# ScalarE copies the values ahead of the keys in the attention steps that open a pair of tiles

**Profiler page.** One profiled execution on the slowest core, in us unless ns is written; L12 is line 12 of the kernel. 1 busy time (PEld: TensorE's weight loads), 2 busy tenths in 40 slices (PEclk: granted clock), 3 DMA queues, 4 the chain that ended last, 5 costly groups with the idle time before them and its releaser, 6 DMA issues.

```text
span 1452.6 us, 44643 instructions
## 1 busy us (share of the span) xinstructions
PE 1362.1 (94%) x14991; PEld 1108.7 (76%) x15023; DVE 1094.5 (75%) x3163; ACT 1217.3 (84%) x3935; POOL 1044.2 (72%) x981
## 2 busy tenths in 40 slices
PE   7987899999999999979998999999999999988996
PEld 6975677777777777767886777777777777777885
DVE  5867788888888888865446888888888888865664
ACT  5767899999999999965665999999999999975785
POOL 5878878887887887853223888888788788853675
PEclk9999999999999999988999999999999999987998
DMA  5101111111111111110000211111111111100011
GB/s 160 42 12 38 34 33 44 37 36 38 38 36 33 43 33 40 34 43 5 0 0 19 60 36 33 38 38 40 33 43 33 37 33 43 34 19 1 22 36 58
DMA packets 48072, 51.91 MB, mean 36 GB/s; under 512 B 6189, under 2 KB 32785, under 8 KB 48017
## 3 DMA queue, kind: packets, MB, share of 16 engines
q1 hardware_dynamic: 45280, 48.65, 12.9%
q10 hardware_dynamic: 2736, 2.58, 0.6%
HBM read 9.26 MB, written 4.19 MB: 9 GB/s over the span
## 4 chain that ended last, share of the span: by engine, by line
PE 62%; ACT 22%; issue 6%; DVE 5%; POOL 3%; DMA 1%; ACTq 0%; SPq 0%; POOLq 0%; DVEq 0%
ACT prob L659 13%; PE ps L1499 9%; PE ps L1359 9%; PE ps L1396 9%; PE ps L1371 7%; PE ps L1530 5%; PE ps L1420 5%; PE ps L1469 4%; PE ps L1436 4%; ACT sq L677 3%; ACT kT L699 3%; ACT va L705 2%; PE ps L1388 2%; PE ps L1456 2%; DMA x<-in_x_dram 1%
## 5 line engine op out<-in xcount | busy, mean ns | idle before, releaser
L659 ACT ACTIVATE prob<-ps,smax 128x128 f32<-128x128 f32 x1024 | 364.9, 390 | 2.2 <-DVE smax L1084 2.2
L1090 DVE TENSOR_TENSOR sT<-ps,tab 128x512 f32<-128x512 f32 x512 | 325.9, 678 | 43.2 <-ACT sq L677 39.7
L478 POOL TENSOR_TENSOR prob<-prob,rsum 128x512 f32<-128x512 f32 x256 | 266.3, 1041 | 111.6 <-DVE rsum L1076 111.5
L463 POOL TENSOR_TENSOR qk_sum<-sT 128x1024 f32<-128x1024 f32 x128 | 302.3, 2362 | 51.7 <-DVE sT L1090 50.3
L1359 PE MATMUL ps<-wqkv_hl,hT 128*128 128x512 f32 x1152 | 330.7, 413 | 1.9 <-DVE u L1195 1.1
L471 POOL TENSOR_TENSOR qk_sum<-qk_sum,rn 128x512 f32<-128x512 f32 x256 | 261.7, 1043 | 63.9 <-DVE rn L1136 58.7
L659 ACT ACTIVATION_READ_ACCUMULATOR prob<-ps,smax 128x1 f32 x1024 | 237.1, 232 | 0.0
L1359 PEld LDWEIGHTS ps<-wqkv_hl,hT 128*128 128x128 f32 x1152 | 198.4, 190 | 30.2 <-issue 1.9
L1084 DVE TENSOR_REDUCE smax<-ps 128x4 f32<-128x512 f32 x256 | 174.8, 683 | 55.1 <-PE ps L1396 53.1
L668 ACT ACTIVATE pT<-ps 128x512 f32<-128x512 f32 x256 | 160.2, 626 | 47.9 <-PE ps L1371 47.9
L1371 PE MATMUL ps<-id_f,prob 128*128 128x128 f32 x1024 | 165.6, 285 | 2.9 <-ACT qT L697 1.9
(11 more groups left out here) (175 smaller groups left out, 2503.4 us busy)
## 6 DMA issues: line engine op xcount, KB each, us to landing
vb<-va SPq DMA_DIRECT2D x224, 128.0 KB, 2.2
xpair<-xf SPq DMA_DIRECT2D x64, 128.0 KB, 2.0
x<-in_x_dram SPq DMA_DIRECT2D x16, 256.0 KB, 2.7
out_dram<-x SPq DMA_DIRECT2D x16, 256.0 KB, 2.3
wqkv_s<-in_wqkv_dram SPq DMA_DIRECT2D x1, 768.0 KB, 4.7
wqkv_s<-in_wqkv_dram ACTq DMA_DIRECT2D x1, 768.0 KB, 4.1
w_s<-in_w_dram ACTq DMA_DIRECT2D x2, 341.0 KB
rot_s<-in_rot_dram SPq DMA_DIRECT2D x1, 512.0 KB, 6.2
```

What stands on the lines that cost most here:

```text
L463: nc.gpsimd.tensor_tensor(qk_sum[:, :, :], qk_c[:, :, :], qk_s[:, :, :], ALU.add).then_inc(summed, 1)
L478: nc.gpsimd.tensor_tensor(part, part, rsum[:, a * PAIRS:(a + 1) * PAIRS].unsqueeze(2).to_broadcast([P, PAIRS, P]), ALU.mult).then_inc(pn_r ...
L659: last = nc.scalar.activation(prob[:, j, :], ps[:, 3 + a, i * P:(i + 1) * P], ACT.Exp, bias=smax[:, j:j + 1], accum_out=psum_p[:, j:j + 1])
L1090: return nc.vector.tensor_tensor(dst[:, w, :].rearrange("p a (h d) -> p a h d", d=DH)[:, :, :, to:to + n], ps[:, w, :].rearrange("p a (h d ...
```

**Old kernel.**

| | before |
|---|---|
| median of 3 runs | 1450.78 us (1449.83 to 1451.86) |
| profiled execution's own time | 1454.39 us |
| its span | 1452.6 us |
| TensorE matmuls busy | 1362.1 us (94%) |
| ScalarE busy | 1217.3 us (84%) |
| VectorE busy | 1094.5 us (75%) |
| GpSimd busy | 1044.2 us (72%) |
| mean granted TensorE clock | 0.975 of full speed |

**Task.**

```python
h = shift_token(x)
q, k, v = jnp.split(h @ wqkv, 3, axis=-1)          # 8 heads of 64
q, k = l2norm(q) * qs, l2norm(k) * ksc
q, k = rotary_xpos(q, k)
o = local_attention(q, k, v)                       # windows of 64, each with the one before it
x = x + o @ wo
# then the layer norm, x = x + (a * gelu(g)) @ w2 + b2
```

**Patch.** In a step that opens a pair, `evict` issues the copy of the values before that of the keys; in the other steps the order stays. The waits move with the copies.

```diff
+                def keys():
+                    if e.there():
+                        act.wait_ge(qkT_done, e.done(2))
+                        nc.scalar.activation(kT[:, :, e.slot * P:(e.slot + 1) * P],
+                                             ps[:, 6, :].rearrange("p (i n) -> p i n", n=P), ACT.Copy).then_inc(qkT_in, 1)
+
+                def values():
+                    if b.there():
+                        act.wait_ge(v_done, b.done())
+                        if b.back(3).there():
+                            act.wait_ge(pv_done, b.back(3).done())
+                        nc.scalar.activation(va[:, b.slot, :, :], ps[:, 2, :].rearrange("p (h d) -> p h d", d=DH),
+                                             ACT.Copy).then_inc(v_in, 1)
...
                     nc.scalar.activation(qT[:, :], ps[:, 5, :], ACT.Copy).then_inc(qkT_in, 1)
-                    act.wait_ge(qkT_done, e.done(2))
-                    nc.scalar.activation(kT[...], ps[:, 6, :]..., ACT.Copy).then_inc(qkT_in, 1)
-                if b.there():
-                    act.wait_ge(v_done, b.done())
-                    if b.back(3).there():
-                        act.wait_ge(pv_done, b.back(3).done())
-                    nc.scalar.activation(va[...], ps[:, 2, :]..., ACT.Copy).then_inc(v_in, 1)
+                if t.opens_pair():
+                    values()
+                    keys()
+                else:
+                    keys()
+                    values()
```

More of the change, by code:

```diff
@@ L697, in evict @@
                     nc.scalar.activation(qT[:, :], ps[:, 5, :], ACT.Copy).then_inc(qkT_in, 1)
-                    act.wait_ge(qkT_done, e.done(2))
-                    nc.scalar.activation(kT[:, :, e.slot * P:(e.slot + 1) * P],
-                                         ps[:, 6, :].rearrange("p (i n) -> p i n", n=P), ACT.Copy).then_inc(qkT_in, 1)
-                if b.there():
-                    act.wait_ge(v_done, b.done())
-                    if b.back(3).there():
-                        act.wait_ge(pv_done, b.back(3).done())
-                    nc.scalar.activation(va[:, b.slot, :, :], ps[:, 2, :].rearrange("p (h d) -> p h d", d=DH), ACT.Copy).then_inc(v_in, 1)
+                if t.opens_pair():
[4 more added lines that the diff above has]
+                    values()
             def exponents(t):
```

**Predicted.** TensorE, almost without a gap in the attention, was taken as the bound, with at most 27.9 us of waits to give back. A loss of 0.10 us in 64 opening steps, about 7 us, gave 1458 us, range 1451 to 1466.

**Outcome.** About level: a run takes 0.5% more time than it did.

The changed kernel takes 1457.93 us (median of 9 runs, 1453.44 to 1459.41), against 1450.78 us before. The ratio is 1.005, with a 95% interval of 1.0034 to 1.0066: a small loss of 7.15 us.

A forecast was written before the change was run, and what follows sets the result against it.

The forecast's parts named there:

- The copy of the values stays where it is: ScalarE, opening steps: the values' projection ends at 512.00 and the copy already starts 0.04 us behind it; no gain expected.
- The way to the other side: Values' projection really ends earlier than modelled: copy starts 0.48 us earlier, 25 us go, 1426 us; chance of faster 0.11.
- ScalarE stands idle rather than doing the keys first: ScalarE, before the values' copy in opening steps: it idles for 0.48 us, and the values land when they did.
- hT comes 0.16 us later and moves the output projection by 0.10 us: Opening steps: hT copies start at 513.48 instead of 513.32; the output projection goes from 515.17 to about 515.27.
- Late keys cost nothing where the mask already started late: Mask product before the scores: keys end at 513.20, so it could start at 513.33, when it does now.
- somewhat more: Opening steps where the mask had started earlier: an added loss that takes 6.4 us to about 7 us.
- The sum: Whole kernel: 0.10 us per opening step, 64 steps in two layers, 6.4 us, then about 7 us in all.

**Why the prediction was right.**

The main cause of the measured loss: the copy of the values could not start earlier, because its input was not ready. ScalarE now stands idle for it 60 times, 19.8 us in all (once, 0.4 us, before), and what lies behind the idle time comes later, above all the two copies to hT (the transposed inputs), by 0.17 us. VectorE's subtraction hands hT on to the output projection; the loads of that projection's weights now wait for the subtraction 28 times, 7.1 us in all, a wait that the profile before does not have. A pair of tiles takes 16.14 us instead of 16.00. An opening step is called here by its mask, of which the two products in front of the scores run over 128 rows in one kind of step and over 64 in the other; the kinds alternate.

*The copy of the values stays where it is.* Right. The prediction read that the values' projection ends 0.04 us before the copy already started, and that ScalarE's own order came to the copy at the same moment. The copy starts 0.98 us behind the start of the projection in both kernels. With the projection cut to one of its three products, the old order (keys first) took 1451.94 us, no change, and the new order (values first) 1433.85 us; so either limit alone holds the copy back, and only both together let it go. With all work kept and TensorE projecting the values ahead of the transposes of the keys, the new order took 1432.5 us.

*The way to the other side*, that the modelled end of the projection is late and 25 us are to be had, did not happen. The Trainium skill's page "Perfetto Trace Analysis", section "Tensor Engine Instruction (MATMUL, LD_WEIGHTS)", says that ends of matmuls are estimates in a profile. Here the estimate held: where the copy does wait, it starts 0.04 us behind that end (516.29 against 515.31 + 0.94 = 516.25).

*ScalarE stands idle rather than doing the keys first.* In one opening step of the changed kernel the transposes of the queries and keys had ended at 515.56 (the eight start at 514.47 and take 1.09 us), 0.73 us before the copy of the values began; the copy of the keys stayed behind it all the same. The Trainium skill's page "TensorE: Matmul & The Clock Gate", section "Architectural detail: the array is 16× 32×32, not 1× 128×128", calls ScalarE's queue strictly first in, first out; the trace agrees, with these 0.73 us.

*hT comes 0.16 us later and moves the output projection by 0.10 us.* Right in mechanism and nearly in size: 0.17 us measured for the copies and for the end of VectorE's subtraction. With hT alone made 0.12 to 0.19 us late in the kernel before, it took 1459.8 us beside 1452.05 us, a loss as large as that of the change. The prediction's 0.10 us per opening step was a little small: the next projection of q and k starts 0.14 us later with the mask over 128 rows and 0.17 us with the mask over 64. The prediction worked that figure out for a step with the mask over 128 rows, where hT is harder to see: the output projection starts 0.08 us later there, but right behind the transposes of the probabilities (0.50 us after they start, 0.49 before), which the late scores put back. The plain wait for hT lies in the other kind, where it starts 0.14 us later although the scores come earlier. One part that was missed is that the output projection takes longer from its start to the next work, 0.87 us instead of 0.81 in the first kind and 0.92 instead of 0.89 in the other.

*Late keys cost nothing where the mask already started late.* This step was wrong by a little. The prediction went by the one mask product in the trace before, at 513.33. The kernel makes two there, and the first has no record in that trace. Where both are recorded with the old order (hT alone made late), the first starts 0.27 us behind the input transposes, its weights loaded right behind theirs. In the changed kernel this load waits for the keys and comes 0.41 us behind the transposes (517.43 against 517.02), so the scores start 0.08 us later. With the mask over 64 rows, where the prediction expected its "somewhat more" from the late keys, the scores start 0.03 us earlier; the larger loss there comes from hT.

*What was not foreseen* is a small gain: the input transposes start 0.08 us earlier, since the copy of the values now comes after a wait and takes 0.60 us instead of 0.68.

*The sum.* 0.10 us and somewhat more, times 64, gave 7 us. The steady part shows 0.136 us, times 64 8.7 us, and the medians differ by 7.15 us. The small errors partly cancel; the exact agreement of the total is luck, and that late hT costs something of this size is not. How the 0.136 us divide is read from starts. With the copy of the probabilities moved behind hT and oT, so that hT is early and the keys stay late, the next projection of q and k starts 0.07 us later than in the kernel before in one kind of step and 0.08 us earlier in the other, so late keys and earlier input transposes all but cancel, and the loss goes with hT. No time of a run shows that split: the same move made a new wait of 0.19 us behind every second opening step (1455.13 us beside 1452.05 us).

**What to carry to other kernels.**

Before an instruction is moved ahead, ask when its input is ready, not only what stands in front of it on its own engine: two limits can lie on each other, and a profile then names just one of them. Here neither the earlier input alone nor the new order alone gave anything, and both together gave 18 us. And an engine that processes in order hands an idle wait on to everything behind it, so look at who needs the instructions that fall back.

**What the runs showed of the hardware.**

ScalarE's records grow along a row without a wait. In the kernel before the exponentials went from 0.36 to 0.43 us over one such row, and the 128x512 copies at its end took 0.66 to 0.68 us; in the changed kernel the copies behind the wait for the values took 0.59 to 0.60 us. The next one started 0.48 to 0.49 us behind in both cases. A copy behind a wait is thus seen by its reader 0.08 us sooner than one at the end of a long row.

The extra instruction of one element per partition was followed by the hT copy after only 0.11 us (516.72 to 516.83), although its own record is 0.20 us long: such instructions overlap, and starts, not durations, tell what one costs.

The name of a wait can mislead. With pT (the transposed probabilities) moved behind the hT copies, most idle time before the output projection was put down to VectorE's subtraction (10.9 us, 28 times); in the steps looked at, of either kind, the subtraction was done 0.46 us before the output projection started and the copy to oT 0.24 us before.

An idle time can be a missing record. Of 64 mask products over 128 rows the traces of the kernels before and after hold 32 each; those with pT moved behind hT and oT, and with hT alone made late, hold all 64. With one record missing, the profile of the changed kernel prints 0.20 us of idle time ahead of the other, though the scores start 0.95 us behind the input transposes with both records as with one.
